# Values of the 64-feature heads streamed as 65 columns instead of 130

### What does this kernel compute?

```python
v = (kv @ Wv).reshape(bsz, k_len, NKV, HD).transpose(0, 2, 1, 3)   # NKV = 4, HD = 64, k_len = 77
groups = NH // NKV                                                  # NH = 16
k = jnp.repeat(k, groups, axis=1)
v = jnp.repeat(v, groups, axis=1)
scores = jnp.einsum('bhqd,bhkd->bhqk', q, k) / math.sqrt(HD)
scores = scores + attention_mask
probs = jax.nn.softmax(scores.astype(jnp.float32), axis=-1).astype(q.dtype)
attn = jnp.einsum('bhqk,bhkd->bhqd', probs, v)
```

### What was edited?

Each head's product streams the 65 columns of its values once. Before, a broadcast view streamed the same 65 columns two times in one instruction, and the second copy fell on the next head's 65 columns of the bank, which that head's own product then overwrote (for the last head of four, on columns 260 to 324, which nobody reads).

```diff
                     vh = 65 * (h // 4)
-
-                    mm = pe.matmul(at_bank(c, name, 130, 65 * i, b).rearrange("q (r d) -> q r d", r=2),
+                    mm = pe.matmul(at_bank(c, name, 65, 65 * i, b),
                                    t.probs[0:nk, at[h]:at[h] + 128],
-                                   v[0:nk, vh:vh + 65].unsqueeze(1).broadcast_to([nk, 2, 65]),
+                                   v[0:nk, vh:vh + 65],
                                    start=True, stop=True, skip_group_check=True)
                     if i == 3:
                         mm.then_inc(filled(c, name, b), 1)
```

### Where does the old version spend its time?

How to read it: one execution, slowest core, us unless ns; L and a number is a source line. 1 busy time by engine, 2 the same in 40 slices (tenths; PEclk the granted TensorE clock), 3 DMA queues, 4 the chain that set the end, 5 groups by cost and what they waited for, 6 DMA issues and landing times.

```text
span 5119.0 us, 174823 instructions
## 1 busy us (share of the span) xinstructions
PE 4412.9 (86%) x65933; PEld 3604.9 (70%) x65933; DVE 3483.0 (68%) x9980; ACT 2081.3 (41%) x3970; POOL 530.6 (10%) x1425
## 2 busy tenths in 40 slices
PE   1788888888888888898898888889888888889885
PEld 1677777777777777777777777777777777777774
DVE  1377667677677767777777766767767776777763
ACT  0234434444444444444444443443444444444441
POOL 0011011011011101101111101101101110110100
PEclk9799999999999999999999999999999999999996
DMA  2000000000000000000000000000000000000000
GB/s 65 3 5 3 9 4 4 8 3 9 3 8 5 3 9 3 9 3 8 5 3 9 3 9 3 3 9 3 9 3 8 5 3 9 3 9 3 3 3 2
DMA packets 65751, 34.98 MB, mean 7 GB/s; under 512 B 35640, under 2 KB 63761, under 8 KB 64913
## 3 DMA queue, kind: packets, MB, share of 16 engines
q1 hardware_dynamic: 64912, 23.29, 2.1%
HBM read 19.07 MB, written 4.19 MB: 5 GB/s over the span
## 4 chain that ended last, share of the span: by engine, by line
PE 61%; issue 15%; DVE 15%; ACT 6%; DVEq 1%; SPq 1%; ACTq 0%; POOL 0%; PEldq 0%; DMA 0%; POOLq 0%
PE pair L742 9%; PE pair L812 7%; PE pair L782 5%; PE pair L872 5%; PE pair L848 5%; PE pair L727 4%; PE pair L908 4%; ACT probs L985 3%; DVE nmax L1265 3%; PE pair L695 3%; PE pair L769 3%; PE pair L776 2%; PE pair L792 2%; PE pair L896 2%; PE pair L750 2%
## 5 line engine op out<-in xcount | busy, mean ns | idle before, releaser
L1265 DVE TENSOR_REDUCE nmax<-pair 128x8 f32<-128x616 f32 (+1 forms) x768 | 686.7, 936 | 301.3 <-PE pair L742 298.3
L985 ACT ACTIVATE probs<-pair 77x1024 f32<-77x1024 f32 (+1 forms) x640 | 617.5, 1016 | 89.6 <-PE pair L792 87.5
L742 PE MATMUL pair<-kT,qT 32*128 32x77 f32 (+1 forms) x9728 | 465.5, 323 | 139.6 <-DVE qT L1294 131.3
L969 ACT ACTIVATE nmT<-pair 128x128 fp32r<-128x128 f32 x384 | 99.2, 276 | 1009.8 <-PE pair L750 1009.6
L742 PEld LDWEIGHTS pair<-kT,qT 32*128 32x128 f32 x9728 | 315.7, 191 | 215.9 <-issue 200.8
L782 PE MATMUL pair<-qT,kT 32*77 32x128 f32 (+1 forms) x10240 | 371.3, 282 | 55.0 <-issue 45.5
L1073 POOL TENSOR_TENSOR rstd<-var,minus_half 128x1 f32<-128x1 f32 x704 | 393.6, 559 | 55.2
L782 PEld LDWEIGHTS pair<-qT,kT 32*77 32x77 f32 (+1 forms) x10240 | 302.8, 162 | 130.1 <-issue 124.1
L1071 POOL TENSOR_TENSOR var<-mv,eps_cols 128x1 f32<-128x1 f32 x512 | 100.4, 196 | 2817.5 <-DVE mv L1319 2817.4
L969 ACT ACTIVATE v<-pair 77x128 f32<-77x128 f32 (+4 forms) x384 | 150.9, 393 | 533.0 <-PE pair L674 533.0
L1302 DVE RECIPROCAL rsum<-pair 128x8 f32<-128x8 f32 x128 | 26.6, 208 | 471.5 <-PE pair L848 471.5
(11 more groups left out here) (198 smaller groups left out, 9282.5 us busy)
## 6 DMA issues: line engine op xcount, KB each, us to landing
x_in<-in_x SPq DMA_DIRECT2D x64, 64.0 KB
out<-y SPq DMA_DIRECT2D x64, 64.0 KB, 1.5
c_in<-in_ctx SPq DMA_DIRECT2D x64, 38.5 KB
mask_in<-in_mask_Bx1xSxS_ff SPq DMA_DIRECT2D x64, 38.5 KB
keys_in<-in_mask_Bx1x1xS_if SPq DMA_DIRECT2D x64, 38.5 KB
key_in<-in_mask_Bx1x1xS_if SPq DMA_DIRECT2D x64, 0.3 KB
W<-in_L_xattn_w_qkv SPq DMA_DIRECT2D x1, 768.0 KB
Wo<-in_L_xattn_Wo SPq DMA_DIRECT2D x1, 512.0 KB
```

The costliest lines, as they stand in the source:

```text
L742: mm = pe.matmul(dst, qT, kT, start=not bs and s == 0, stop=s == halves - 1, skip_group_check=True)
L969: act.activation(dst, src, ACT.Identity, scale=scale, bias=bias).then_inc(event[c], 1)
L985: act.activation(t.probs[0:nk, 1024 * u:1024 * u + 1024], both_banks(c, name)[0:nk, :], ACT.Exp, bias=t.key_bias[0:nk, :] if a == 0 else 0 ...
L1265: dve.tensor_reduce(t.nmax[:, 8 * u:8 * u + 8].rearrange("p (j h) -> p j h", j=2), src, AX.X, ALU.max, negate=True).then_inc(score_read[c], 1)
```

### How long did it take before?

| | |
|---|---|
| time before, median of 3 runs | 5118.6 us (5108.72 to 5135.41) |
| profiled execution | 5121.2 us, span 5119.0 us |
| TensorE busy, matmuls | 4412.9 us, 86% |
| TensorE busy, weight loads | 3604.9 us, 70% |
| VectorE busy | 3483.0 us, 68% |
| ScalarE busy | 2081.3 us, 41% |
| mean granted TensorE clock | 0.972 of full |
| chain that ended last | PE 61%, issue 15%, DVE 15%, ACT 6% |
| the changed line (L848) in that chain | 5% |

### What was predicted before the run?

TensorE was taken to bound the kernel in this stage; 2048 records at -3 to +4 ns each gave -6 to +8 us, with a possible 6 us more from the clock: no change, leaning upward, 5125 us, range 5085 to 5185.

### What happened to the run time?

Change in run time: +2.0%.

The changed kernel took 5231.72 us, median of 6 runs (5206.38 to 5241.11), against 5128.1 us for the kernel before, median of 6. The ratio is 1.0196, with a 95% interval of 1.0164 to 1.0227: slower by 2%, where no change was forecast. The profiled execution took 5212.9 us, span 5210.7 us, 91.7 us more than the profiled one of before.

The account below looks back on a forecast made before the run.

Parts of the forecast that it names:

- The pace: 64-feature probabilities-times-values products: time per record doesn't follow streamed columns below 128; 112 to 119 ns against 115, -6 to +8 us.
- The strongest way to the other side: Same products: time per record follows the columns after all, 65 of 130 halve the 246 us, kernel 4996 us; no separate chance.
- the 5057 us for 90 ns a record: Same products: a milder gain, each record falling to 90 ns from 120 ns, would give a kernel of 5057 us.
- The path: Same stage: 2048 records, 246 us, all on TensorE's critical path; VectorE does the same work as before.
- The clock: Same stage: fewer streamed columns make TensorE less busy and may lower the granted clock; one stage in ten losing 1 us, 6 us more.

### Why was the prediction wrong?

The pace. The prediction held that the step of a product doesn't follow its columns below 128, and gave 112 to 119 ns against 115, so -6 to +8 us. It was right. At full clock the products with 65 columns start every 113.1 ns, those with 130 every 115.0 ns: 2048 records save 4 us. The strongest way to the other side, 4996 us with the pace halved, didn't come. (That price and the 5057 us for 90 ns a record take 120 ns as the step of before, which is the length of the stage over its 32 records; from the 115 ns between starts they would be 5001 and 5067 us.) That the weight load sets this floor is the reading that fits: the Trainium skill, "TensorE: Matmul & The Clock Gate", section on LDWEIGHTS, gives a load of P columns as P / 1.2 ns, by which 107 ns is the estimate for the 128 columns here. The measured 113 to 115 ns, and that 65, 97 and 130 columns change it by only 2 ns, agree with that. No run changed the width of the weights, so it is not shown.

The path. The products were said to lie on the path whole, and VectorE to do the same work. Both hold: VectorE was busy 3483.0 us before and 3483.3 us after; of the 91.7 us that the span grew, 88.1 us are TensorE's busy time; and with each product of 130 columns done four times, an added record lengthened the kernel by 116 ns, about its own step.

The clock. This step failed, and it is the main cause of the measured slowdown. The prediction named the risk that fewer columns lower the granted clock, but sized it at 6 us: one stage in ten, losing 1 us. Both factors were too small. With 65 columns, 28 of the 64 stages of the fourth attention in the trace ran partly at half clock, where it had been 1 of 64 with 130. And the price was not the stage's alone, since the low clock lasted into the following stage: the changed stages took 33.0 us more in all, and the untouched stages right behind them (L812) 48.9 us more. That is 81.9 us of the 91.7 us by which the profiled execution grew, about 3 us for each of the 27 newly caught stages, where 1 us for one stage in ten had been put down.

That the width does it is shown by undoing it without the copy: with 130 contiguous columns, the second half of them other values that nobody reads, the kernel took 5118.3 us, 1.0012 of before (0.9991 to 1.0033). With 97 columns it took 5175.1 us, 1.0141 of before, with 15 of 64 stages touched. And in two further kernels with every product done four times over, an added record cost 221 ns with 65 columns and 116 ns with 130: a long train of narrow products runs at half clock, and a train of wide ones at full.

What misled. The risk was read from a stretch of 8 us with the clock at 0.81 in which TensorE was busy 5.68 us, that is, from busy time. Split in three, the same stretch shows another kind of fall, behind a pause:

```profile
2472.00:2473.50 1.50, 1.50 (x14) 1.33 (x12) 0.99 (x4) 1.49 (x2) 0.39 (x1) 1.00 0.06 16
2473.50:2476.91 3.41, 1.09 (x21) 0.76 (x24) 1.26 (x2) 2.01 (x5) 0.00 (x0) 1.00 0.04 12
2476.91:2480.00 3.09, 3.09 (x58) 2.71 (x49) 2.64 (x4) 1.27 (x1) 0.00 (x0) 0.50 0.00 0
```

There TensorE was busy 1.09 of 3.41 us before the clock fell. In the changed stage it fell in the middle of products without a gap, which this stretch could not have told. Busy time doesn't tell how much of a step is spent on streaming. In the trains of 65 columns (each product four times) the engine showed as busy for 22.41 of 22.41 us with the clock at 0.50. What could have been read before is how much of each step the array streams. Two pairs of records with 512 columns (L674), which start at 2514.63 and 2534.57 us in the trace of the kernel before, are followed by these lines:

```profile
2515.49 0.68 PE L750 MATMUL pair<-host,nm 128*128 128x128 f32 x2
...
2535.54 1.08 PE L826 MATMUL pair<-probs,ones 77*32 77x128 f32 x32
```

So two such records take 0.86 and 0.97 us, 0.84 to 0.95 ns a column. By that estimate 130 columns are 109 to 123 ns, about the whole step of 115; 97 columns are 81 to 92 of 114 ns; 65 columns are 55 to 62 of 113, about half. The second copy cost about 2 ns a record and filled the rest. That the clock follows this share is a reading that fits the three widths; the runs show that it follows the width, and don't separate the streaming from what goes with it, such as the columns written to PSUM. The Trainium skill says, in the same page under "What's actually happening", that the clock gate is set by "how busy the PE has been recently". The runs fit that only if busy doesn't mean the profile's busy share, which was 22.41 of 22.41 us at half clock.

Why in some turns and not in others the clock fell, with the same work ahead of the stage (the clock was at 1.00 when the stage began in both turns shown), no run here settles.

### What carries over to other kernels?

Where a stage's step doesn't follow its streamed columns (113 to 115 ns here, from 65 to 130), streaming fewer of them saves next to nothing, and it can take the clock from that stage and from the next one. Before trimming the moving operand of a dense stage, divide the streamed time of a product by its step; if trimming leaves a large part of each step without a stream, expect the granted clock of that stage to become the question. When untouched lines of one engine grow after a change with the same counts, look at the granted clock of those stretches, in windows as short as the stage, not at its mean over the execution.

### What did the runs show of the hardware?

Work that nobody reads can pay: 65 surplus columns in each product bought 2% of the kernel's time. The effect is graded over the kernel, because it depends on how many stages are caught (1, 15 and 28 of 64 at 130, 97 and 65 columns, in one trace each, with 5118, 5175 and 5232 us), while each stretch of the clock is at one of two levels. With 65 columns, the clock came back within the next stage or up to 1 us behind it in 26 of the 28 cases; the products of that stage (L812) stream 128 columns each, four of them side by side into 32 partitions each.
